# Causal attention of 16 heads of 8: products in row groups of 32, row maxima over both halves in one VectorE instruction

## The edit

The queries are kept once (`qc`, 128 columns for a group), without the zeros, and every first and second product contracts over the 32 rows of its own head. The transposes of queries drop from four to one for a group (one `qt` step for all four groups of a tile, one transpose in each `fill`). A first product goes to one of four banks of its own; for t = 1 the two halves go to neighbouring banks, and VectorE adds the mask and takes the maximum of 512 or 1024 columns in one instruction, in place of a reduction for each half, a TensorE mask product and a maximum of the two. A second product now is four matmuls of 128 keys x 128 queries, one for each key tile of a half, that fill one bank for one head; the mask is written first, with a bfloat16 product of 128 columns for each head. Scores, transposes and the rest share three banks. The values are multiplied in sets of 16 (four key tiles of four heads), one set behind the scores, and eight buffers of exponentials stand in place of four.

```diff
-SU, HB, GB, PB, KS, QK = 10, 4, 10, 4, 3, 4
+SU, HB, GB, PB, KS, QK = 10, 4, 10, 8, 3, 4
...
-BESIDE, ALL = (0, 5, 6), (0, 1, 2, 3, 4, 5, 6)
+BESIDE, MAXIMA, OTHERS = (0, 5, 6), (0, 1, 2, 3), (4, 5, 6)
...
-PV_LAG = 2
+PV_LAG = 1
...
     def maxima(t, g):
-        return [("max", t, g, h, half) for h in range(GH) for half in range(t + 1)]
+        return [("max", t, g, h) for h in range(GH)]
 
     def scores(t, g):
-        return [("score", t, g, j) for j in range(CT * (t + 1))]
+        return [("score", t, g, half, h) for half in range(t + 1) for h in range(GH)]
...
+    at = {}
+    fill = ("ln", "route", "weights", "kv", "kt", "qt", "fill", "score", "yout", "final", "project", "gate", "up", "turn")
+    n = 0
+    for s in ALL_STEPS[:-len(STEPS)]:
+        if s[0] in fill:
+            at[s] = BESIDE[n % len(BESIDE)]
+            n += 1
+    n, m, ring = 0, 0, OTHERS
+    for s in STEPS:
+        if s == ("gate", 0, 0):
+            n, ring = 0, MAXIMA + OTHERS
+        if s[0] == "max":
+            at[s] = MAXIMA[m % len(MAXIMA)]
+            m += s[1] + 1
+        elif s[0] in fill:
+            at[s] = ring[n % len(ring)]
+            n += 1
     return at
...
+UNITS = [s[1:4] for s in SCORES if s[4] == 0]
...
-        mask_qk = sb("mask_qk", [P, P], BF16)
+        shade = sb("shade", [P, 2 * CW])
...
-        qz = sb("qz", [P, len(OWN), G, GH * P], F32R)
-
-        stq = sb("stq", [P, len(OWN), H * ZS], F32R)
+        qc = sb("qc", [P, len(OWN), G, P], F32R)
+
+        stq = sb("stq", [P, len(OWN), H, SL], F32R)
...
+        junk = sb("junk", [P, 2, 2 * CW], BF16)
...
-        bank = [ctx.enter_context(nc.psum_tensor(f"bank{i}", [P, CW], F32))[:, :] for i in range(8)]
+        psum = ctx.enter_context(nc.psum_tensor("bank", [P, 8 * CW], F32))
+        bank = [psum[:, i * CW:(i + 1) * CW] for i in range(8)]
...
+            link(pool.memset(shade[:, :], 0.0))
+            pool.affine_select(mask_kq[:, :], zeros[:, :], [[1, P]], ALU.is_ge, FAR, base=0, channel_multiplier=-1)
+            pool.affine_select(shade[:, CW:CW + P], zeros[:, :], [[-1, P]], ALU.is_ge, FAR, base=0, channel_multiplier=1)\
...
-                if s[0] in ("qt", "fill"):
+                if s[0] == "qt":
+                    act.wait_ge(qz_full, NUMBER[s] + 1)
+                    act.activation(qc[:, s[1], :, :], bank_of(s).rearrange("p (g n) -> p g n", g=G), ACT.Copy)\
+                        .then_inc(qz_ready, 1)
+                if s[0] == "fill":
                     t, g = s[1:]
                     act.wait_ge(qz_full, NUMBER[s] + 1)
-                    act.activation(qz[:, t, g, :], bank_of(s), ACT.Copy).then_inc(qz_ready, 1)
+                    act.activation(qc[:, t, g, :], bank_of(s)[:, 0:P], ACT.Copy).then_inc(qz_ready, 1)
                 if s[0] == "score":
                     n = NUMBER[s]
                     act.wait_ge(b_full, n + 1)
                     if n >= PB:
-                        act.wait_ge(pv_done, n - PB + 1)
+                        act.wait_ge(pv_done, (n - PB) // GH + 1)
                     act.activation(pb[:, n % PB, :], bank_of(s), ACT.Exp, scale=SCALE).then_inc(p_ready, 1)
...
                 if s[0] == "max":
-                    t, g, h, half = s[1:]
-                    dve.wait_ge(a_full, NUMBER[s] + 1)
-                    dve.tensor_reduce(mx[:, t, g * GH + h, half:half + 1], bank_of(s), AX.X, ALU.max).then_inc(a_free, 1)
+                    t, g, h = s[1:]
+                    n = NUMBER[s]
+                    dve.wait_ge(a_full, n + 1)
+                    if n >= 2:
+                        dve.wait_ge(a_free, n - 1)
+                    w, b = (t + 1) * CW, BANK_OF[s] * CW
+                    dve.tensor_tensor_reduce(junk[:, n % 2, 0:w], psum[:, b:b + w], shade[:, 2 * CW - w:2 * CW], 1.0, LEAST,
+                                             ALU.add, ALU.max, mx[:, t, g * GH + h:g * GH + h + 1]).then_inc(a_free, 1)
                 if s[0] == "neg":
                     t, g = s[1:]
                     heads = slice(g * GH, (g + 1) * GH)
-                    q, m = queries(t), mx[:, t, heads, 0]
-                    dve.wait_ge(a_free, NUMBER[("max", t, g, GH - 1, t)] + 1)
-                    if t:
-                        m = both[:, heads]
-                        link(dve.tensor_tensor(m, mx[:, t, heads, 0], mx[:, t, heads, 1], ALU.max))
+                    q, m = queries(t), mx[:, t, heads]
+                    dve.wait_ge(a_free, NUMBER[("max", t, g, GH - 1)] + 1)
                     link(dve.tensor_scalar(q[:, heads, M_HI], m, -1.0, None, ALU.mult))
                     dve.scalar_tensor_tensor(out=q[:, heads, M_LO], in0=m, scalar=-1.0,
...
                                         skip_group_check=True)
                     ins.then_inc(down_done, 1)
 
-            def values(n):
-
-                _, t, g, j = SCORES[n]
-                pe.wait_ge(p_ready, n + 1)
-                pe.wait_ge(v_ready, CT * (t + 1))
-                if n == 0:
+            def values(u):
+
+                t, g, half = UNITS[u]
+                pe.wait_ge(p_ready, GH * (u + 1))
+                pe.wait_ge(v_ready, CT * (half + 1))
+                if u == 0:
                     pe.wait_ge(x_ready, 2 * CAUSAL)
-                if t and g == 0 and j == 0:
+                if u == G:
                     pe.wait_ge(ysb_ready, 1)
-                for h in range(GH):
-                    ins = pe.matmul(ACC[h * SL:h * SL + HD + 1, g * P:(g + 1) * P], va[:, j, g * GH + h, :],
-                                    pb[:, n % PB, h * P:(h + 1) * P], start=(j == 0), stop=True,
-                                    skip_group_check=True)
+                for j in range(CT):
+                    for h in range(GH):
+                        p = pb[:, (GH * u + h) % PB, j * P:(j + 1) * P]
+                        ins = pe.matmul(ACC[h * SL:h * SL + HD + 1, g * P:(g + 1) * P], va[:, half * CT + j, g * GH + h, :],
+                                        p, start=(half == j == 0), stop=True, skip_group_check=True)
                 ins.then_inc(pv_done, 1)
...
-                if s[0] in ("qt", "fill"):
+                if s[0] == "qt":
+                    t = s[1]
+                    pe.wait_ge(*turned(OWN[t]))
+                    T = take(BANK_OF[s], (qz_ready, NUMBER[s] + 1))
+                    for g in range(G):
+                        ins = pe.transpose(T[:, g * P:(g + 1) * P].bitcast(F32R),
+                                           stq[:, t, g * GH:(g + 1) * GH, :].rearrange("p h n -> p (h n)"), identr[:, :])
+                    ins.then_inc(qz_full, 1)
+                if s[0] == "fill":
                     t, g = s[1:]
                     T = take(BANK_OF[s], (qz_ready, NUMBER[s] + 1))
                     if s == ("fill", 0, 1):
                         spin(BANK_OF[s], 10)
-                    if s[0] == "qt":
-                        pe.wait_ge(*turned(OWN[t]))
-                    else:
-                        pe.wait_ge(neg_ready, NUMBER[("neg", t, g)] + 1)
-                    for h in range(GH):
-                        o = g * GH * ZS + h * P
-                        ins = pe.transpose(T[:, h * P:(h + 1) * P].bitcast(F32R), stq[:, t, o:o + P], identr[:, :])
-                    ins.then_inc(qz_full, 1)
+                    pe.wait_ge(neg_ready, NUMBER[("neg", t, g)] + 1)
+                    pe.transpose(T[:, 0:P].bitcast(F32R),
+                                 stq[:, t, g * GH:(g + 1) * GH, :].rearrange("p h n -> p (h n)"), identr[:, :])\
+                        .then_inc(qz_full, 1)
                 if s[0] == "max":
-                    t, g, h, half = s[1:]
-                    pe.wait_ge(qz_ready, NUMBER[("qt", t, g)] + 1)
+                    t, g, h = s[1:]
+                    pe.wait_ge(qz_ready, NUMBER[("qt", t)] + 1)
                     pe.wait_ge(kt_ready, CT * (t + 1))
-                    dst = take(BANK_OF[s], (a_free, NUMBER[s] + 1))
-                    ins = pe.matmul(dst, qz[:, t, g, h * P:(h + 1) * P], kt[:, g, tok(half)], start=True, stop=True)
-                    if half == t:
-                        ins = pe.matmul(dst[:, 0:P], identb[:, :], mask_qk[:, :], start=False, stop=True,
-                                        skip_group_check=True)
+                    row = slice(h * SL, (h + 1) * SL)
+                    for half in range(t + 1):
+                        dst = take(BANK_OF[s] + half, (a_free, NUMBER[s] + 1))
+                        ins = pe.matmul(dst, qc[row, t, g, :], kt[row, g, tok(half)], start=True, stop=True)
                     ins.then_inc(a_full, 1)
                 if s[0] == "score":
-                    t, g, j = s[1:]
+                    t, g, half, h = s[1:]
                     n = NUMBER[s]
                     pe.wait_ge(qz_ready, NUMBER[("fill", t, g)] + 1)
-                    dst = take(BANK_OF[s], (p_ready, n + 1))
-                    ins = pe.matmul(dst, kt[:, g, j * P:(j + 1) * P], qz[:, t, g, :], start=True, stop=True)
```

(72 more changed lines are left out.)

## The computation

```python
x = x + 0.5 * ffn0(layernorm(x))             # (2, 1024, 128)
x = x + linear_attention(layernorm(x))
x = x + 0.5 * ffn0(layernorm(x))
x = x + 0.5 * moe(layernorm(x))              # 16 experts, top 2, and a shared one
x = x + causal_attention(layernorm(x), w_qkv, w_proj)
x = x + 0.5 * moe(layernorm(x))

def causal_attention(x, w_qkv, w_proj):      # H = 16, D = 8, T = 1024
    q, k, v = heads(x @ w_qkv)
    q, k = rope(q), rope(k)
    att = einsum('bhtd,bhsd->bhts', q, k) * D ** -0.5
    att = softmax(where(causal, att, lowest), axis=-1)
    return heads_back(einsum('bhts,bhsd->bhtd', att, v)) @ w_proj
```

## The kernel as it stood

| | before |
|---|---|
| median of 3 runs | 240.28 us (239.79 to 240.78) |
| profiled execution | 239.5 us |
| span of the slowest core (0) | 237.8 us |
| spans of all cores | 232.5 to 237.8 us |
| TensorE (PE) busy | 212.9 us, 90% |
| VectorE (DVE) busy | 135.4 us, 57% |
| ScalarE (ACT) busy | 108.5 us, 46% |
| GpSimd (POOL) busy | 71.7 us, 30% |

### One profiled run, no edit

One profiled execution on the slowest core, in us unless ns is written; L12 is line 12 of the kernel. 1 busy time (PEld: TensorE's weight loads), 2 busy tenths in 40 slices (PEclk: granted clock), 3 DMA queues, 4 the chain that ended last, 5 costly groups with the idle time before them and its releaser, 6 DMA issues.

```text
span 237.8 us, 4244 instructions; the slowest of 8 cores (232.5 to 237.8 us)
## 1 busy us (share of the span) xinstructions
PE 212.9 (90%) x1483; PEld 148.9 (63%) x1483; DVE 135.4 (57%) x420; ACT 108.5 (46%) x207; POOL 71.7 (30%) x111
## 2 busy tenths in 40 slices
PE   8698799899998899999899989299999999996886
PEld 3477666654787586899688856145544444445685
DVE  0653754887335966123779689914776764234460
ACT  2279656601842434122145316227655557865141
POOL 2677420605941201994732423500000000103200
PEclk9779999999999999999999999769999999999599
DMA  4391000000000029849500000000000000000000
GB/s 123 126 334 56 0 1 1 4 0 0 0 3 0 3 48 223 181 115 211 119 0 0 4 0 0 0 3 1 3 0 3 0 3 0 3 1 3 0 0 23
DMA packets 4686, 9.49 MB, mean 40 GB/s; under 512 B 533, under 2 KB 1047, under 8 KB 4666
## 3 DMA queue, kind: packets, MB, share of 16 engines
q1 hardware_dynamic: 4516, 9.21, 15.7%
q10 hardware_dynamic: 150, 0.01, 0.1%
HBM read 9.02 MB, written 0.20 MB: 39 GB/s over the span
## 4 chain that ended last, share of the span: by engine, by line
PE 35%; DVE 13%; issue 1%; ACT 1%; POOL 1%; DVEq 0%; POOLq 0%
PE bank L1344 6%; PE bank L1396 6%; PE bank L1386 5%; DVE mx L1048 2%; PE bank L1138 2%; DVE hn L847 2%; PE bank L1379 2%; PE bank L1329 2%; PE bank L1134 2%; PE bank L1139 2%; PE bank L1140 2%; PE bank L1301 2%; DVE rot L453 1%; DVE rot L455 1%; DVE rot L448 1%
## 5 line engine op out<-in xcount | busy, mean ns | idle before, releaser
L1048 DVE TENSOR_REDUCE mx<-bank 128x1 f32<-128x512 f32 x48 | 31.0, 684 | 16.4 <-PE bank L1388 10.6
L771 ACT ACTIVATE pool<-bank 128x512 f32<-128x512 f32 x48 | 28.4, 597 | 15.3 <-PE bank L1396 11.0
L387 POOL TENSOR_TENSOR hbuf<-pool,gb 128x512 f32<-128x512 f32 x19 | 23.9, 1279 | 30.7 <-DVE pool L1025 26.8
L1134 PE MATMUL bank<-still 128*128 128x512 bf16 x95 | 27.5, 444 | 3.2 <-DVE mx L1048 2.1
L526 POOL TENSOR_SCALAR rtmp<-mv 128x4 f32<-128x4 f32 (+1 forms) x12 | 4.2, 350 | 85.0 <-DVE mv L837 84.7
L1025 DVE TENSOR_TENSOR pool<-sg,bank 128x512 f32<-128x512 f32 (+1 forms) x26 | 17.0, 661 | 18.3 <-PE bank L1140 17.4
L744 ACT ACTIVATE sg<-bank 128x512 f32<-128x512 f32 (+1 forms) x26 | 14.8, 580 | 23.7 <-PE bank L1140 23.6
L1396 PE MATMUL bank<-qz,kt 128*128 128x512 f32 x48 | 22.7, 476 | 0.0
L1301 PEld LDWEIGHTS bank<-dw,hbuf 128*128 128x128 f32 x160 | 19.7, 191 | 1.8 <-POOL hbuf L387 0.9
L1301 PE MATMUL bank<-dw,hbuf 128*128 128x128 f32 x160 | 20.1, 276 | 0.2 <-POOL hbuf L387 0.2
L847 DVE TENSOR_SCALAR hn<-x,mv,rs 128x128 f32<-128x128 f32 x42 | 14.5, 404 | 10.1 <-POOL rs L527 6.0
(11 more groups left out here) (200 smaller groups left out, 434.1 us busy)
## 6 DMA issues: line engine op xcount, KB each, us to landing
gb<-cw_rows SPq DMA_DIRECT2D x8, 512.0 KB, 8.6
gb<-cw_rows SPq DMA_DIRECT2D x4, 256.0 KB, 11.4
pool<-gw_in SPq DMA_DIRECT2D x1, 640.0 KB, 7.7
pool<-uw_in SPq DMA_DIRECT2D x1, 640.0 KB, 8.9
dw<-dw_in SPq DMA_DIRECT2D x1, 640.0 KB, 8.8
x<-x_in SPq DMA_DIRECT2D x2, 256.0 KB, 5.5
pool<-q_in SPq DMA_DIRECT2D x2, 256.0 KB, 5.9
pool<-wa_in SPq DMA_DIRECT2D x1, 393.0 KB, 5.0
```

Source lines behind the costliest of these rows:

```text
L387: eng.tensor_tensor(hbuf[:, m % HB, :], su[:, m % SU, :], gb[:, m % GB, :], ALU.mult)\
L771: act.activation(pb[:, n % PB, :], bank_of(s), ACT.Exp, scale=SCALE).then_inc(p_ready, 1)
L1048: dve.tensor_reduce(mx[:, t, g * GH + h, half:half + 1], bank_of(s), AX.X, ALU.max).then_inc(a_free, 1)
L1134: pe.matmul(bank[b], still[:, :], still[:, :].unsqueeze(1).to_broadcast([P, CT, P]), start=True, stop=True, skip_group_check=True)
```

## Expected

TensorE was taken to bound the attention from about 158 to 216 us: 240.3 - 3 (scores and values) - 3.5 (query transposes) - 3 (mask products of the maxima dropped) + 3 (VectorE's maxima, three banks) = 234 us, range 229 to 250.

## Timing with the edit

The edit cost 7.5% of the run time.

The changed kernel takes 258.04 us against 240.24 us for the kernel before (medians of 10 runs each); the ratio is 1.075, with a 95% interval of 1.070 to 1.080. It is slower by 18 us, and lies above the forecast range.

A forecast was written before the change was run, and what follows sets the result against it.

The forecast's parts named there:

- The transposes: Query transposes fall from 64 to 16; some 36 of the 48 dropped lie in the TensorE-bounded stretch, saving 3.5 us.
- The masks of the scores: Mask products written before the scores in the attention: about even before and after the change.
- The named way to the other side: Narrow float32r products of 128 columns stream at float32 pace, 0.26 us each, giving about 250 us; chance of slower 0.37.
- The narrow products' pace: Attention scores: 16 narrow products, a weight load every 0.11 us, take about 1.75 us, where four wide ones took 1.7.
- The set of values: Attention values in sets of 16: 1.1 us against four times 0.34; 0.25 us less for each of 12 sets.
- 3 us were given back: VectorE's maxima hardly shrink and begin to bound where TensorE gets faster; with three score banks, 3 us added.

## Afterwards

### Why the prediction was wrong

The forecast was 234 us, from TensorE's pace at full clock; the changed kernel took 258.0 us against 240.2.

**The main cause, which no term of the sum had.** With products of 32 rows TensorE's granted clock stayed at half, 1.2 GHz, from 163 us at the latest until after 226 us on every core, most of the attention (0.50 to 0.52 on all eight cores from 160 to 225 us, 0.95 to 1.00 before). Two pairs show that the rows bring it. In the kernel before, with nothing changed but 48 maxima products on 32 rows, the clock of those 65 us fell to 0.55 to 0.61 on seven cores, and the kernel took 268.5 us in place of 238.6. And the changed kernel, given zero-padded queries, ended at about 263 us on a median core with 32 rows (clock 0.52 to 0.55) and at 240 us with 128 rows (0.92 to 0.96 on seven cores), with the same instructions.

**The failed step.** The prediction took prices from stretches at clock 1.0 (0.43 and 0.34 us for a score and its values, 0.11 us between loads) and carried them into a stretch whose clock depends on what runs in it. The PEclk row stood beside the rows that it used. In the kernel before, 48 maxima products on 32 rows cost 30 us. Most of that is the clock: two of 48 core spans of that kernel kept the full clock, with means of 0.979 and 0.972, and ended after 238.5 and 241.0 us, against about 233 us for cores of the kernel before at 0.978. The 5 to 8 us between them are the price of the rows at full clock, for which the prediction had no term either: a full-height score behind a 32-row product took 0.43 us where it took 0.23, and a mask 0.16 where it took 0.07.

**Where the time went.** The chain of waits of core 4, from 155 us to the last addition of the attention (215.4 us before, 234.0 after), holds in us:

| part of the chain | before | after |
|---|---|---|
| scores and maxima products, masks of the maxima | 28.7 | 35.5 |
| values | 15.4 | 21.8 |
| masks of the scores | 1.6 | 4.4 |
| transposes of the queries | 4.4 | 1.6 |
| waits for ScalarE's exponentials, and TensorE's time between products ("issue") | 1.4 | 7.4 |

The transposes came out nearly as forecast, 2.9 us less in place of 3.5. The masks of the scores, held to be about even, cost 2.8 us. Whether the clock or the three banks bring the waits was not separated. One price was also read too high: a score took 0.43 us where the values of another stood before it, but behind a maxima product or its mask mostly 0.23 to 0.30 us, and the 48 scores made 15.0 us of this chain, 0.31 each.

**The named way to the other side did not happen either.** It was that a narrow float32r product streams at the pace of a float32 one, 0.26 us, which would give about 250 us. At full clock eight of them on 32 rows took 0.60 us, 0.075 each, and on 128 rows 0.90 us, 0.11 each. The slower time came by another road, and the chance of 0.37 for slower was given for a reason that the runs refute.

**The narrow products' pace was right.** 0.11 us between weight loads was the estimate for a product; 0.11 to 0.13 us was measured on 128 rows at full clock, and less on 32 rows, where heads overlap. At half clock they need 1.05 us for eight, so sixteen take 2.1 us, where four wide ones at full clock take 1.7 us at 0.43 us each and 1.2 us at the mean of 0.31. The Trainium skill, page "TensorE: Matmul & The Clock Gate", section "Why this matters for your kernels", says that one product of 32 rows takes as long as one of 128 and that the gain is in tiles that run at once. The traces agree: at full clock, behind value products, a maxima product of 512 columns took 0.42 to 0.43 us in the chain of waits on 32 rows and on 128. Eight narrow products on two groups of rows took 0.60 us, against 0.90 us for eight of full height.

**The set of values was mis-sized by little.** 1.1 us was estimated for 16 value products and 0.99 us measured at full clock, against 1.36 us in four parts. At half clock it is 1.82 us, so the saving turned into a loss of 0.46 us for each of 12 sets, 5.5 us.

**VectorE was no limit.** 3 us were given back for its maxima and the three banks, should TensorE get faster. Its maxima took 29.6 us in place of 31.0, as forecast; it waited 27.5 us for TensorE's first products. ScalarE's wait for scores before their exponentials rose from 15.3 to 34.0 us. As TensorE got slower, this term was not put to the test.

**What more work does.** Adding 48 full-height bfloat16 products of 512 columns to the changed kernel did not raise its clock; they took 25.8 us and the kernel 284.7 us. Their operands are zeros, so what full-height products of other data would do is open. The clock here does not follow how busy TensorE is: in the kernel before with 32-row maxima it was busy 10.00 of 10 us at clock 0.50. The Trainium skill, the same page, section "Part 1: The HAM clock gate", puts the clock down to how busy the engine has been. The traces differ, by the profile's busy time: in the padded pair TensorE was busy 57.7 to 58.5 of 65 us at clock 0.52 to 0.55, and 55.1 to 56.3 us at 0.92 to 0.96, with only the height of the products changed. Here the measurement decides.

**Still open.** No execution of the changed kernel held the full clock over the attention: its mean clock was 0.789 to 0.844 on every core of twelve executions. So what the change would give without the clock was not measured. Seven cores of the padded kernel on 128 rows ended at 237.3 to 241.0 us, against 232.5 to 237.8 for the kernel before, but that kernel carries longer copies and has lost the overlap. How much of the 22 to 24 us between the padded kernels is clock, and how much the turns between products of different height, was not separated. Rows bring the low clock on most cores, not on all: why two of 48 core spans kept the full clock with 32-row maxima, and why one core of eight stayed at the lower level for 30 us with 128 rows and the same instructions as the others, was not found. Nothing between 32 and 128 rows was tried.

### What to carry to other kernels

Before costing a product that uses fewer rows of TensorE, look at the granted clock of the stretch that it goes to, and count a return to half clock among the outcomes: here 48 such products among full ones cost 30 us, some 5 to 8 of them without the clock. Zero padding that looks like waste can be what keeps the clock; with zeros in the other rows the product gives the same numbers. Test it by changing the rows alone, an edit of a line or two, and read PEclk core by core, since the slowest one sets the time.

### What the runs showed of the hardware

- TensorE stayed at half clock for tens of microseconds, busy 87 to 100% of the stretch from 160 to 225 us, in six kernels with products of 32 rows, and was mostly at full clock in the two without (busy 85 to 95%).
- The same instructions can run at either level: in the padded kernel with 128 rows the clock was 1.00 on core 4 and 0.50 on core 1 from 170 to 190 us, and rose to 1.00 on core 1 only at 196 us.
- A 512-column float32r product on 32 rows takes as long as one on 128 at full clock (0.42 to 0.43 us in the chain of waits, behind value products), but the full-height product behind it takes longer: 0.43 in place of 0.23 us for a score right behind it, 0.16 in place of 0.07 us for a mask of 128 columns.
- Eight float32r products of 128 columns on two row groups take 0.60 us at full clock, eight on 128 rows 0.90 us; at half clock sixteen on 128 rows take 3.68 us and eight on 32 rows 1.05 us.
- One VectorE instruction that adds a mask and takes the maximum needs 0.66 us for 512 columns and 1.23 us for 1024, and a 0.08 us read of the accumulator follows it, against 0.684 us for a plain reduction of 512.
